# Context attention: the last tile of 49 keys folded to 256 columns by groups of heads, and a new order of the steps on all engines

### What is the reference?

```python
y_dca = y[:, -DCA:, :]                 # 16 rows
y_main = y[:, :-DCA, :]                # 1585 rows
...
kv = jnp.concatenate([y_main @ Wk + bk, y_main @ Wv + bv], axis=-1)
kv = kv.reshape(b, s2, H, 2 * HD)      # H = 16 heads of HD = 32
k = _ln(kv[..., :HD], kn_w, kn_b)
v = kv[..., HD:]
qT = q.transpose(0, 2, 1, 3)
ctx = _attn(qT, k.transpose(0, 2, 1, 3), v.transpose(0, 2, 1, 3))
```

### Which lines change?

The thirteenth tile's 49 keys are laid out twice: heads 0 to 7 on partitions 0 to 48, heads 8 to 15 on partitions 64 to 112, each with 256 columns. All elementwise steps of this tile work on 113 partitions and 256 columns. Its K and V products are 12 matmuls in place of 6, of 256 columns in place of 512, on the two halves of the output rows. Its transposed keys go into a buffer of their own, kt, by one transpose of 113 x 512 in place of one of 64 x 1024. Its bias is copied once into the folded form. Its scores and values have as many matmuls and columns as before, on other partitions in the second half of the units. The lists of the order of the steps, of TensorE, ScalarE, VectorE and GpSimd, are new (one line of GpSimd's stays).

```diff
@@ -49,20 +49,21 @@
 
 
 ORDER = """
-    PE: pv2-- v9-- k12-- s4-- m3-- v10-- pv3-- s5-- m4-- k0- v11-- pv4-- m5-- s6-- k1- v12-- s7-- pv5-- m6--
-    PE: k2- pv6-- m7-- s8-- v0- k3- pv7-- s9-- m8-- pv8-- v1- k4- s10-- m9-- v2- pv9-- m10-- s11-- k5- m11--
-    PE: v3- s12-- m12-- pv10-- v4- tb-- k6- s13-- v5- k7- pv11-- v6- k8- s0- pv12-- pv13-- k9- v7- s1- m0-
-    PE: k10- pv0- s2- m1- v8- k11- m2- s3- pv1-
-    ACT: e5-- rp10-- vh11-- sq0- kh10-- e6-- rp11-- r6-- vh12-- yh1- kh11-- e7-- rp12-- sq1- e8-- kh12-- sq2-
-    ACT: vh0- r0- sq3- e9-- rp0- vh1- kh0- e10-- vh2- rp1- r1- sq4- e11-- yh2- vh3- kh1- sq5- e12-- rp2- vh4-
-    ACT: r2- kh2- qh-- sq6- rp3- vh5- yh3- kh3- e13-- rp4- sq7- vh6- kh4- r3- sq8- rp5- e0- kh5- vh7- rp6- e1-
-    ACT: sq9- kh6- e2- vh8- sq10- rp7- yh0 r4- kh7- e3- rp8- vh9- sq11- kh8- e4- rp9- vh10- sq12- r5- kh9-
-    DVE: kl10-- m5-- hat11-- kc1- rd0- m6-- kl11-- vl12-- kc2- hat12-- rd1- o0-- m7-- kc3- vl0- m8-- kl12--
-    DVE: rd2- hat0- vl1- rd3- m9-- kl0- kc4- m10-- vl2- hat1- m11-- kc5- vl3- m12-- kl1- t-- rd4- rd5- hat2-
-    DVE: qs-- vl4- kc6- kl2- ql-- hat3- vl5- kc7- kl3- rd6- hat4- rd7- kc8- kl4- vl6- hat5- o1-- kc9- kl5-
-    DVE: rd8- vl7- hat6- m0- kc10- rd9- m1- kl6- vl8- hat7- rd10- kc11- kl7- m2- hat8- vl9- kc12- kl8- m3-
-    DVE: rd11- hat9- vl10- m4- kl9- kc0 hat10- vl11- rd12-
-    POOL: lo8-- nw0- lo9-- nw1- lo10-- yl2- lo11-- nw2- lo12-- yl3- qm- lo13-- nw3- lo0- lo1- lo2- nw4- yl0
+    PE: pv4-- s6-- k1- m5-- v12-- s7-- pv5-- k2- pv6-- m6-- s8-- v0- pv7-- k3- s9-- m7-- v1- pv8-- s10-- m8--
+    PE: k4- v2- pv9-- s11-- m9-- v3- pv10-- m10-- s12-- k5- m11-- v4- pv11-- s13-- m12-- k6- v5- tb-- k7- v6-
+    PE: pv12-- s0- k8- v7- pv13-- s1- m0- k9- v8- pv0- s2- m1- k10- v9- k11- pv1- s3- m2- v10- k12- pv2- s4-
+    PE: m3- k0 pv3- s5- m4- v11-
+    ACT: e4-- sq12-- r5-- rp9-- e5-- kh9-- vh11-- sq0- rp10-- e6-- kh10-- r6-- vh12-- yh1- rp11-- e7-- sq1-
+    ACT: kh11-- e8-- rp12-- vh0- sq2- kh12-- r0- e9-- rp0- vh1- sq3- kh0- e10-- rp1- vh2- sq4- e11-- vh3- kh1-
+    ACT: r1- yh2- e12-- rp2- vh4- sq5- kh2- e13-- r2- rp3- vh5- sq6- kh3- qh-- yh3- rp4- vh6- sq7- kh4- e0-
+    ACT: rp5- r3- vh7- kh5- e1- sq8- rp6- yh0 vh8- kh6- e2- sq9- sq10- rp7- vh9- r4- kh7- e3- rp8- sq11- vh10-
+    ACT: kh8-
+    DVE: rd0- kl10-- kc1- m5-- hat11-- vl12-- kc2- o0-- rd1- kl11-- m6-- hat12-- vl0- kc3- kl12-- rd2- m7--
+    DVE: hat0- vl1- m8-- kl0- kc4- rd3- vl2- rd4- m9-- hat1- vl3- m10-- kl1- kc5- m11-- hat2- vl4- m12-- rd5-
+    DVE: t-- kl2- kc6- hat3- qs-- vl5- kl3- kc7- ql-- hat4- vl6- rd6- rd7- kl4- kc8- hat5- o1-- vl7- kl5- kc9-
+    DVE: m0- hat6- rd8- vl8- kl6- kc10- m1- rd9- hat7- vl9- kc11- kl7- m2- hat8- kc12- rd10- kl8- rd11- m3-
+    DVE: vl10- hat9- m4- kc0 kl9- vl11- hat10- rd12-
+    POOL: lo8-- nw0- lo9-- lo10-- lo11-- nw1- yl2- nw2- lo12-- yl3- lo13-- qm- lo0- nw3- yl0 lo1- lo2- nw4-
     POOL: lo3- lo4- nw5- lo5- lo6- nw6- yl1 lo7-
...
-        kk = sb("kk", [P, 2, 2 * GROUPS, KCOLS], F16)
+        kk = sb("kk", [P, 2, 2 * GROUPS, (KT - 1) * P], F16)
+        kt = sb("kt", [P, 2, GROUPS, P], F16)
+        bt = sb("bt", [P, D // 2])
...
         def rows(i):
-            return P if i < KT - 1 else TAIL
+            return P if i < KT - 1 else 64 + TAIL
+
+        def width(i):
+            return D if i < KT - 1 else D // 2
+
+        def heads(i):
+            return width(i) // HD
+
+        def tail_rows(half):
+            return slice(64 * half, 64 * half + TAIL)
...
         def extent(j):
 
-            return (P, 512) if len(tiles_of(j)) == 2 else (TAIL, 256)
+            return (slice(0, P), 512) if len(tiles_of(j)) == 2 else (tail_rows(j // TPAIRS), 256)
...
                 def turn(b, i):
-                    n, r = b * KT + i, -(-rows(i) // 64) * 64
+                    n = b * KT + i
                     sp.wait_ge(kl_done, n + 1)
                     if b >= 2:
                         sp.wait_ge(s_done, (b - 2) * UNITS + TPAIRS + i // 2 + 1)
-                    sp.dma_start_transpose(kk[:, b % 2, :, i * P:i * P + r],
-                                           khl[0:r, n % 2].rearrange("p a d -> p (a d)")).then_inc(turned[n % 2], 16)
+                    if i < KT - 1:
+                        sp.dma_start_transpose(kk[:, b % 2, :, i * P:(i + 1) * P],
+                                               khl[:, n % 2].rearrange("p a d -> p (a d)")).then_inc(turned[n % 2], 16)
+                    else:
+                        sp.dma_start_transpose(kt[:, b % 2], khl[:, n % 2, 0, :]).then_inc(turned[n % 2], 16)
...
+                for half in range(2):
+                    q = slice(64 * half, 64 * half + 64)
+                    act.activation(bt[q, :], bk[q, half * D // 2:(half + 1) * D // 2], ACT.Copy).then_inc(bt_ok, 1)
...
                     need(act, red_done, n - 1)
-                    act.activation(sq[0:r, t, :], kc[0:r, kc_slot(at, i), :], ACT.Square, scale=SCALE).then_inc(sq_done, 1)
+                    w = width(i)
+                    act.activation(sq[0:r, t, 0:w], kc[0:r, kc_slot(at, i), 0:w], ACT.Square, scale=SCALE).then_inc(sq_done, 1)
...
                     if at.nb >= 2:
                         act.wait_ge(pv_done, 2 + (at.nb - 2) * UNITS + TPAIRS + i // 2 + 1)
-                    act.activation(v[0:r, at.nbp, i, :, 0:HD], ps_v[0:r, :].rearrange("p (h d) -> p h d", d=HD),
+                    act.activation(v[0:r, at.nbp, i, 0:heads(i), 0:HD], ps_v[0:r, 0:width(i)].rearrange("p (h d) -> p h d", d=HD),
...
-                    dve.scalar_tensor_tensor(out=kc[0:r, kc_slot(at, i), :], in0=ps_k[0:r, :], scalar=1.0 / WSCALE,
-                                             in1=bk[0:r, :], op0=ALU.mult, op1=ALU.add).then_inc(kc_done, 1)
+                    bias, w = (bk, D) if i < KT - 1 else (bt, D // 2)
+                    if n == KT - 1:
+                        dve.wait_ge(bt_ok, 2)
+                    dve.scalar_tensor_tensor(out=kc[0:r, kc_slot(at, i), 0:w], in0=ps_k[0:r, 0:w], scalar=1.0 / WSCALE,
+                                             in1=bias[0:r, :], op0=ALU.mult, op1=ALU.add).then_inc(kc_done, 1)
...
-                    dve.tensor_reduce(var[0:r, (at.nbp * TPAIRS + p) % 2, i % 2, :], sq[0:r, t, :].rearrange("p (h d) -> p h d", d=HD), AX.X, ALU.add)\
+                    dve.tensor_reduce(var[0:r, (at.nbp * TPAIRS + p) % 2, i % 2, 0:heads(i)],
+                                      sq[0:r, t, 0:width(i)].rearrange("p (h d) -> p h d", d=HD), AX.X, ALU.add)\
...
-                    dve.tensor_tensor(ps_h[0:r, :].rearrange("p (h d) -> p h d", d=HD),
-                                      kc[0:r, kc_slot(at, i), :].rearrange("p (h d) -> p h d", d=HD),
-                                      ps_h[0:r, RSTD:D].unsqueeze(2).broadcast_to([r, H, HD]), ALU.mult)\
+                    w, hh = width(i), heads(i)
+                    dve.tensor_tensor(ps_h[0:r, 0:w].rearrange("p (h d) -> p h d", d=HD),
+                                      kc[0:r, kc_slot(at, i), 0:w].rearrange("p (h d) -> p h d", d=HD),
+                                      ps_h[0:r, w - hh:w].unsqueeze(2).broadcast_to([r, hh, HD]), ALU.mult)\
...
-                    dve.scalar_tensor_tensor(out=khl[0:r, n % 2, 1, :], in0=ps_h[0:r, :], scalar=1.0,
-                                             in1=khl[0:r, n % 2, 0, :], op0=ALU.add, op1=ALU.subtract)\
+                    w = width(i)
+                    part = khl[0:r, n % 2].rearrange("p a d -> p (a d)")[:, w:2 * w]
+                    dve.scalar_tensor_tensor(out=part, in0=ps_h[0:r, 0:w], scalar=1.0,
+                                             in1=khl[0:r, n % 2, 0, 0:w], op0=ALU.add, op1=ALU.subtract)\
...
-                    dve.scalar_tensor_tensor(out=v[0:r, at.nbp, i, :, VLO:OW],
-                                             in0=ps_v[0:r, :].rearrange("p (h d) -> p h d", d=HD), scalar=1.0 / WSCALE,
-                                             in1=v[0:r, at.nbp, i, :, 0:HD], op0=ALU.mult, op1=ALU.subtract)\
+                    w, hh = width(i), heads(i)
+                    dve.scalar_tensor_tensor(out=v[0:r, at.nbp, i, 0:hh, VLO:OW],
+                                             in0=ps_v[0:r, 0:w].rearrange("p (h d) -> p h d", d=HD), scalar=1.0 / WSCALE,
+                                             in1=v[0:r, at.nbp, i, 0:hh, 0:HD], op0=ALU.mult, op1=ALU.subtract)\
...
                     o = (i - c * PER) * P
                     for c in range(KC):
                         for a, (part, wpart) in enumerate(steps):
-                            for half in range(0, r, 64):
-                                h = min(64, r - half)
-                                m = pe.matmul(out[half:half + h, :], part[:, n % 2, c, o + half:o + half + h], w[:, wpart, c, :],
-                                              start=(c == 0 and a == 0), stop=(c == KC - 1 and a == 2))
+                            for half in range(2):
+                                if i < KT - 1:
```

(21 more changed lines are left out.)

### What did one profiled run look like?

One profiled execution on the slowest core, in us unless ns is written; L12 is line 12 of the kernel. 1 busy time (PEld: TensorE's weight loads), 2 busy tenths in 40 slices (PEclk: granted clock), 3 DMA queues, 4 the chain that ended last, 5 costly groups with the idle time before them and its releaser, 6 DMA issues. The chain is left out here.

```text
span 3056.3 us, 103347 instructions
## 1 busy us (share of the span) xinstructions
PE 2793.6 (91%) x42025; PEld 1761.7 (58%) x42025; DVE 2558.9 (84%) x4146; ACT 2268.2 (74%) x4155; POOL 1612.8 (53%) x2006
## 2 busy tenths in 40 slices
PE   7789999999999778789996779999999999968889
PEld 3346666666666556577774435666666666645646
DVE  6599999999999656768885779999999999957752
ACT  5479999999999754446664448999999999963431
POOL 1257777777777543212223326777777777752200
PEclk9899999999999889899998989999999999979989
DMA  4354654554554244348885345545545555430020
GB/s 127 86 96 84 98 91 87 97 88 88 96 89 83 56 160 153 133 165 302 302 305 152 102 88 87 98 87 89 96 89 90 94 89 96 75 91 1 1 75 28
DMA packets 542754, 329.52 MB, mean 108 GB/s; under 512 B 459382, under 2 KB 504566, under 8 KB 536523
## 3 DMA queue, kind: packets, MB, share of 16 engines
q1 hardware_dynamic: 534314, 295.63, 43.7%
q0 software_dynamic: 7680, 25.17, 2.7%
q10 hardware_dynamic: 288, 2.10, 0.2%
HBM read 181.86 MB, written 36.09 MB: 71 GB/s over the span
## 5 line engine op out<-in xcount | busy, mean ns | idle before, releaser
L335 POOL TENSOR_TENSOR a_elo<-a_e 128x1024 f16<-128x1024 f32 x428 | 854.5, 1997 | 272.4 <-ACT a_e L422 272.4
L592 PE MATMUL a_ps_k<-l_wk,a_yh 128*64 128x512 f16 (+1 forms) x3200 | 580.2, 386 | 32.2 <-POOL a_yl L317 22.0
L592 PE MATMUL a_ps_v<-l_wv,a_yh 128*64 128x512 f16 (+1 forms) x3200 | 577.5, 384 | 17.4 <-DVE a_v L482 16.8
L493 DVE TENSOR_REDUCE a_mx<-a_ps_m 128x2 f32<-128x1024 f32 x384 | 466.7, 1215 | 13.3 <-PE a_ps_m L618 12.0
L420 ACT ACTIVATE a_e<-a_ps_t 128x1024 f32<-128x1024 f32 x428 | 409.7, 957 | 33.6 <-PE a_ps_t L652 27.3
L422 ACT ACTIVATE a_e<-a_ps_t 128x1024 f16<-128x1024 f32 x428 | 410.8, 960 | 0.0
L652 PE MATMUL a_ps_t<-a_qb,a_kk 64*128 64x128 f16 (+1 forms) x9672 | 351.1, 219 | 8.1 <-ACT a_e L422 7.8
L652 PEld LDWEIGHTS a_ps_t<-a_qb,a_kk 64*128 64x128 f16 (+1 forms) x9672 | 281.5, 96 | 120.1 <-issue 88.6
L592 PE MATMUL a_ps_k<-l_wk,a_yl 128*64 128x512 f16 (+1 forms) x1600 | 322.6, 383 | 0.0
L592 PE MATMUL a_ps_v<-l_wv,a_yl 128*64 128x512 f16 (+1 forms) x1600 | 320.6, 380 | 0.0
L592 PEld LDWEIGHTS a_ps_k<-l_wk,a_yh 128*64 128x64 f16 (+1 forms) x3200 | 191.3, 110 | 221.1 <-issue 49.4
(11 more groups left out here) (415 smaller groups left out, 5316.0 us busy)
## 6 DMA issues: line engine op xcount, KB each, us to landing
l_land<-in_ctx SPq DMA_DIRECT2D x96, 384.0 KB, 3.8
l_ob<-in_m_w SPq DMA_DIRECT2D x32, 1024.0 KB, 7.9
f_w<-in_m_w SPq DMA_DIRECT2D x32, 512.0 KB, 4.9
eo_dram<-f_e_eo SPq DMA_DIRECT2D x32, 512.0 KB, 4.6
l_land<-in_ctx SPq DMA_DIRECT2D x32, 433.0 KB, 4.4
a_kk<-a_khl SPq DMA_TRANSPOSE x416, 3.1
qs_dram<-p_q SPq DMA_DIRECT2D x32, 128.0 KB, 2.4
dca_dram<-p_od SPq DMA_DIRECT2D x16, 256.0 KB, 2.4
```

Of the source, the lines that this page charges most:

```text
L335: pool.tensor_tensor(rest[0:r, :, 0:w], full[0:r, :, 0:w], high[0:r, :, 0:w], ALU.subtract)\
L493: dve.tensor_reduce(mx[:, g, :, c], ps_m[:, :, :], AX.X, ALU.max).then_inc(mx_done, 1)
L592: m = pe.matmul(out[half:half + h, :], part[:, n % 2, c, o + half:o + half + h], w[:, wpart, c, :], start=(c == 0 and a == 0), stop=(c == ...
```

### What were the times without the change?

| | before |
|---|---|
| median of three runs | 3063.67 us (3058.69 to 3066.0) |
| profiled execution, own time | 3058.08 us |
| profiled execution, span | 3056.3 us |
| mean granted TensorE clock | 0.96 |
| TensorE busy | 2793.6 us (91%), 42025 matmuls |
| VectorE busy | 2558.9 us (84%) |
| ScalarE busy | 2268.2 us (74%) |
| GpSimd busy | 1612.8 us (53%) |
| 16 DMA queues, hardware share | 43.7% of their span |

### What was predicted before the run?

TensorE and VectorE, both full, were taken to bound the kernel: 32 batches each 1.25 us shorter give 40 us, less about 2 for filling and draining, order zero: 3064 - 38 = 3026 us, range 3008 to 3046.

### Did it help?

Change in run time: -1.1%.

The changed kernel took 3028.45 us (median of 4 runs, 3023.31 to 3029.54) against 3062.49 us of the kernel before. The ratio is 0.9886, with a 95% interval of 0.9869 to 0.9903: 34 us faster. The forecast was 3026 us. In the profiled executions the span fell from 3056.3 to 3026.6 us.

A forecast was written before the change was run, and what follows sets the result against it.

The forecast's parts named there:

- TensorE and VectorE are full at once, so the time falls by the work that leaves both: Both context-attention stages: TensorE busy 59.86 and VectorE 59.32 of 60 us, no wait to remove; the scarcer saving counts.
- VectorE saves 5 x 0.27 us in each batch: Tail operations kc, rd, hat, kl and vl become 256 wide, saving 1.3 us per batch on VectorE.
- TensorE saves 12 x 0.11 us in each batch: Tail's K and V products, folded into pairs of 256 columns, together save 1.3 us per batch on TensorE.
- ScalarE loses about 0.8 us: Three tail operations on ScalarE are halved, by scaling about 0.8 us less, so that engine stays behind.
- Each of 32 batches gets shorter by 1.25 us, 40 us in all, less 2 us for filling and draining: Per batch a little under both engines' 1.3 us; filling and draining the pipeline return less: 38 us off 3064.
- The new order counts as zero: New step order, the uncertain term: could win some 20 us at most from VectorE's idle time, or lose as much.
- The way to a slower kernel: Chains such as root, hat, high and low of K wait 1.6 us more per batch: 3077 us; chance of slower 0.07.

### Why was the prediction right?

The main cause of the 34 us is that folding the 49-key tail takes about 1.3 us of work per batch off TensorE and off VectorE, the two engines that were full together. With the fold alone, under the old order of steps, the kernel took 3026.5 and 3032.0 us on two occasions, against 3056.3 and 3053.1 us of the kernel before beside it. The new order alone took 3069.3 us. A turn of the pipeline, which brings it one batch further, got shorter by 1.05 us.

Two engines had to get lighter at once. Windows over 600 us of layer 0, before and after (us, busy of TensorE, its weight loads, VectorE, ScalarE, GpSimd, granted clock, DMA share, GB/s):

```profile
300.00:900.00 600.00, 598.71 (x11496) 366.01 (x11492) 592.67 (x951) 570.29 (x1056) 454.56 (x566) 1.00 0.54 92
```

```profile
300.00:900.00 600.00, 596.30 (x11832) 374.61 (x11828) 591.73 (x967) 575.68 (x1074) 462.21 (x582) 1.00 0.53 93
```

- **TensorE and VectorE are full at once, so the time falls by the work that leaves both: right.** With TensorE's tail products done twice and all else as changed, a turn of the pipeline took 56.80 us in place of 55.97, and VectorE's idle time in 600 us rose from 8.3 to 14.8 us. With VectorE's five tail operations widened to 512 elements again, a turn took 57.14 us and TensorE's idle time rose from 3.7 to 13.1 us. Under the same lists of steps the unfolded kernel needs 57.43 us a turn: with VectorE's saving alone (and ScalarE's) 0.63 us of it go, with TensorE's alone (and ScalarE's) 0.29 us, with all of them 1.46 us. Either saving by itself loses more than half of its 1.3 us; against that unfolded kernel, its engine's idle time grows by 0.5 us a turn for VectorE's and 0.7 us for TensorE's. What ScalarE's saving is worth by itself was not tested.
- **VectorE saves 5 x 0.27 us in each batch: right in size.** A folded tail step takes 0.33 to 0.34 us until the next starts and 409 to 424 ns by its record, where the 49-row one took 0.59 to 0.60 us and 668 to 677 ns. The five together save 1.3 us.
- **TensorE saves 12 x 0.11 us in each batch: right in size.** The tail's V product, with the same step behind it before and after, fell from 1.39 to 0.77 us, since the two halves of the output rows work at once: six pairs, 0.11 us apart. The K product fell from 1.39 to 0.66 us, but 0.1 us of that is due to the step that now follows it. By busy time TensorE lost 1.28 us a turn (56.90 to 55.62).
- **ScalarE loses about 0.8 us: a little large.** Its squares, high K and high V of the tail fell from 616, 674 and 604 ns to 418, 474 and 375 ns, 0.63 us together. ScalarE was busy 570 of 600 us, so the miss should cost nothing; no run shows it. The three groups before:

```profile
L392 ACT ACTIVATE a_khl<-a_ps_h,a_one 49x512 f16<-49x512 f32 x32 | 21.6, 674 | 2.0 <-DVE a_ps_h L467 2.0
...
L367 ACT ACTIVATE a_sq<-a_kc 49x512 f32<-49x512 f32 x32 | 19.7, 616 | 0.0
...
L400 ACT ACTIVATE a_v<-a_ps_v 49x512 f16<-49x512 f32 x32 | 19.3, 604 | 11.3 <-PE a_ps_v L592 11.2
```

- **Each of 32 batches gets shorter by 1.25 us, 40 us in all, less 2 us for filling and draining: too large.** A full turn got shorter by 1.05 us (57.02 to 55.97), and there are 28 such turns between the first and fifteenth marks of the two layers, which hold 29.2 of the 29.7 us; filling, draining and all between gave back 0.5 us, where some 3 us were counted on (four batches of 1.25 us, less 2). The rest of the 1.3 us went into small waits. TensorE's idle time a turn rose from 0.12 to 0.35 us (1.29 of 600 us before, 3.70 after), and that is the whole difference between the 1.28 us it lost and the 1.05 us the turn lost. On VectorE the sum of the median distances between successive starts, form by form, covers 98.8% of that stretch before and 98.0% after. By this estimate its waits rose from 0.7 to 1.1 us a turn; its idle time shows only 0.07 us of the rise, because records of successive operations overlap. Part of what is taken from two full engines that wait for each other is lost to their waits.
- **The new order counts as zero: wrong, though small.** Timed side by side, the fold took 3032.0 us with the old lists and 3024.1 us with the new: 8 us. The same lists without the fold cost 13 us (3069.3 against 3056.3 us). So the order has no worth of its own; it fits the shorter tail steps and misfits the long ones. By their ratios the fold alone brought 29 us (0.9905 of 3056.3) and 23 us (0.9926 of 3053.1) on its two occasions, where 38 were expected of it. The two misses are of opposite signs, and that they nearly cancel is luck: it is why the forecast of 3026 us came within 3 us of the measured 3028.45.
- **The way to a slower kernel, an order that puts dependent steps too near together and costs 51 us: did not come**, though an order that costs something is real, since the new lists are a loss of 13 us where the tail is not folded. Which steps wait there was not followed up.

Where the order's 8 us lie is only partly known. The 28 turns hold 3.4 us of them in one pair of traces and 4.7 us in the other. The rest is not shown to be the order's: outside the turns, two traces of the fold with the old lists differ from each other by more than 12 us.

### What carries over to other kernels?

A partial tile of few rows cost the elementwise engines as much as a full one here (672 against 680 ns on VectorE, 604 against 616 ns for high V on ScalarE). It cost TensorE as much too, since it left one half of the output rows empty (1.39 against 1.30 us). Fold such a tile, so that the empty partitions take half of the columns. Before crediting such a saving, look whether a second engine is as full, and take the smaller of the two savings, less a fifth to a third for the waits between them (of 1.3 us 1.05 reached the turn with the new lists, 0.9 with the old ones). Lay the order of steps anew after the durations changed, and time it with them: the same lists cost 13 us without the fold here and saved about 8 us with it.

### What was not expected of the hardware?

The two full engines did not act as a plain maximum of two sums. Giving TensorE its 1.32 us back made a turn 0.83 us longer, giving VectorE its 1.33 us back 1.17 us longer, and both at once, with ScalarE's work too (the new lists on the unfolded kernel), 1.46 us longer: more than either, less than the sum of 2.00. A plain maximum of the two busy times would have given about 1.0, 0.6 and 1.0 us. This is an estimate: the work given back, less the idle time of 0.35 us (TensorE) and 0.77 us (VectorE) a turn that the changed kernel had.

Halving the elements per partition did not halve ScalarE's operations: 674 to 474 ns for high K, 604 to 375 ns for high V, so by an estimate from these two points 150 to 270 ns of each do not depend on the width. On VectorE the distance of starts fell from 0.60 to 0.34 us.
